# Four graph layers on one core: biases in a constant row, packed weight loads, reciprocal rows by DMA

## The diff under test

The x1, x2 and x3 tiles are 129 wide, with a constant 1 in the last column, and the transposes take columns 1 to 128 of them. The layer norm makes a row's sum zero, so column 0 is minus the sum of the others; weights are re-expressed by a matrix `lift` for that, and the freed weight row carries the biases of q, k, v, of layer L3 and the two rank-one terms of L1's logits. The second hg3 matmul goes, relu1 and c_qk2 become one instruction each, and xw1 is 256 wide in one bank. The host packs the weights, so six loads take the place of 21; the later setup moves from xT1(0) to s2_rows(0), its bias split from h1(0) to s0(0), with 8 steps in place of 16. The reciprocals are turned by one transpose of 8 columns, copied as 8 rows, and spread over the partitions by two DMAs. All places in PLAN are new.

```diff
 PLAN = {
-    "sync": [("load", -926), ("aside", 8981), ("store", 11940)],
+    "sync": [("load", 352), ("rs_in", 6788), ("aside", 8464), ("store", 10579)],
...
-    "xw1": [("a", "xw_sb"), ("a", "xw_sb")],
+    "xw1": [("a", "xw_sb")],
...
-        x1 = ring("x1", [T, D])
+        x1_all = sb("x1", [P, RING["x1"], T, D + 1])
+        x1 = lambda n: x1_all[:, n % RING["x1"]]
...
-                if n == 0:
-                    for dst, src in loads[W0_LOADS:]:
+                if n == WEIGHTS_AFTER:
+                    sp.wait_ge(sem("dve_setup"), 2)
+                    for dst, src in weight_loads:
                         sp.dma_start(dst, src).then_inc(sem("weights_loaded"), 16)
+
+            def rs_in(n):
+                sp.wait_ge(sem("rs_sb"), n + 1)
+                free(sp, "rs_row", n, "onT_sb")
+                for k in range(T):
+                    sp.dma_start(rs_row(n)[:, k * P:(k + 1) * P],
+                                 rs_turned(n)[k * HEADS:(k + 1) * HEADS].rearrange("h (a i) -> h a i", a=1)
+                                 .broadcast_to((HEADS, DK, P))).then_inc(sem(f"rs_in{n % RING['rs_row']}"), 16)
...
-                pe.wait_ge(sem("consts_ready"), 1)
-                pe.wait_ge(sem("w0_loaded"), 16 * W0_LOADS)
-                pe.transpose(ps[:, 0, 0:P], w_in[:, W0, :], ident[:, :])
-                pe.matmul(ps[:, 0, P:P + 2], w_in[:, W0, :], cols[:, A1:A2 + 1],
-                          start=True, stop=True).then_inc(sem("setup_pe"), 1)
+                pe.wait_ge(sem("w0_loaded"), 16)
+                pe.matmul(ps[:, 0, 0:2], first_w[:, W0], first_w[:, 0:2], start=True, stop=True)\
+                    .then_inc(sem("setup_pe"), 1)
...
+            def lifted(o, w, bias=None):
+
+                last = pe.matmul(o, lift[:, :], w, start=True, stop=(bias is None))
+                if bias is not None:
+                    last = pe.matmul(o, last_row[:, :], bias, start=False, stop=True)
+                return last
...
-                    last = pe.transpose(o[:, k * P:(k + 1) * P], src(n)[:, k, :], ident[:, :])
+                    last = pe.transpose(o[:, k * P:(k + 1) * P], src(n)[:, k, 1:D + 1], ident[:, :])
...
                 last.then_inc(sem("s2_ps"), 1)
+                if n == 0:
+                    setup_later()
...
-                pe.wait_ge(sem("rs_rep_ready"), n + 1)
-                for k in range(T):
-                    last = pe.transpose(o[:, k * P:(k + 1) * P], rs_rep(n)[:, k, :], ident[:, :])
-                last.then_inc(sem("rs_ps"), 1)
+                pe.wait_ge(sem("rsum2_ready"), n + 1)
+                pe.transpose(o[0:T * HEADS, 0:P], rsum2(n).rearrange("p t h -> p (t h)"), ident[:, :])\
+                    .then_inc(sem("rs_ps"), 1)
...
-                    pe.matmul(o[:, k * 2 * D:(k + 1) * 2 * D], xT3(n)[:, k * P:(k + 1) * P], hg_w[:, :],
-                              start=True, stop=False)
-                    last = pe.matmul(o[:, k * 2 * D:(k + 1) * 2 * D], ones_bf[:, :], hg_parts[:, :],
-                                     start=False, stop=True)
+                    last = pe.matmul(o[:, k * 2 * D:(k + 1) * 2 * D], xT3(n)[:, k * P:(k + 1) * P], hg_w[:, :],
+                                     start=True, stop=True)
...
-                nc.scalar.copy(rs_row(n), bank("rs_rows", n)[:, 0:N]).then_inc(sem("rs_sb"), 1)
+                if n >= RING["rs_row"]:
+                    act.wait_ge(sem(f"rs_in{n % RING['rs_row']}"), 16 * T * (n // RING["rs_row"]))
+                rows = slice(0, T * HEADS)
+                nc.scalar.copy(rs_turned(n)[rows, :], bank("rs_rows", n)[rows, 0:P]).then_inc(sem("rs_sb"), 1)
...
-                for k in range(T):
-                    last = nc.scalar.activation(relu(n)[:, k, :], bank("z1", n)[:, k * N:(k + 1) * N], ACT.Relu,
-                                                bias=xw1(n)[:, k, D:D + 1], scale=(1.0 - SLOPE) / SLOPE)
-                last.then_inc(sem("relu_ready"), 1)
+                nc.scalar.activation(relu(n).rearrange("p t n -> p (t n)"), bank("z1", n), ACT.Relu,
+                                     scale=(1.0 - SLOPE) / SLOPE).then_inc(sem("relu_ready"), 1)
...
-                nc.scalar.activation(qT(n), o[:, 0:N], ACT.Identity, bias=cols[:, BQS:BQS + 1], scale=SCALE)
-                nc.scalar.activation(kT(n), o[:, N:2 * N], ACT.Identity, bias=cols[:, BK:BK + 1])\
-                    .then_inc(sem("qk_sb"), 1)
+                nc.scalar.copy(qkT(n).rearrange("p a n -> p (a n)"), bank("qk2", n)).then_inc(sem("qk_sb"), 1)
...
             def onT2(n):
                 dve.wait_ge(sem("agg_ps2"), n * HEADS + HEADS)
-                dve.wait_ge(sem("rs_sb"), n + 1)
+                dve.wait_ge(sem(f"rs_in{n % RING['rs_row']}"), 16 * T * (n // RING["rs_row"] + 1))
...
-            def rs_rep_(n):
-                pool.wait_ge(sem("rsum2_ready"), n + 1)
-                free(pool, "rs_row", n, "rs_ps")
-                nc.gpsimd.tensor_copy(rs_rep(n).rearrange("p t (h d) -> p (t h) d", h=HEADS),
-                                      rsum2(n).rearrange("p t (h a) -> p (t h) a", a=1)
-                                      .to_broadcast([P, T * HEADS, DK])).then_inc(sem("rs_rep_ready"), 1)
```

More of the change, by code:

```diff
@@ L56 @@
 FIRST_BANK = {"a": 0, "b": 4}
+WEIGHTS_AFTER = 0
 PSUM_USES = {
@@ L138, in build @@
         minus_half = sb("minus_half", [P, T])
[L139 to L144, removed]
+        lift = sb("lift", [P, P])
+        last_row = sb("last_row", [P, P])
+        first_w = sb("first_w", [P, 2 * D + 2])
+        l1_w = sb("l1_w", [P, 4 * D + 2])
+        l2_w = sb("l2_w", [P, 4 * D])
+        l3_w = sb("l3_w", [P, 2 * D])
+        bias_rows = sb("bias_rows", [P, 5 * D])
+        bo_row = sb("bo_row", [P, D])
+        w0_w = first_w[:, 0:D + 2]
+        l1_part = sb("l1_part", [P, 2, P])
+        ax_row = sb("ax_row", [P, P])
+        g_part = sb("g_part", [P, P])
         M1 = sb("M1", [P, P])
[L146 to L149, removed]
+        xw_w = sb("xw_w", [P, 2 * D])
+        qkv_w = sb("qkv_w", [P, 3 * D])
         hg_w = sb("hg_w", [P, 2 * D])
-        hg_bias = sb("hg_bias", [P, 2 * D])
-        ones_row = sb("ones_row", [P, P])
         ones_bf = sb("ones_bf", [P, P], BF16)
         bo_parts = sb("bo_parts", [P, D], BF16)
-        hg_parts = sb("hg_parts", [P, 2 * D], BF16)
-        low_parts = sb("low_parts", [P, 3, 2 * D], BF16)
+        low_parts = sb("low_parts", [P, 3, D], BF16)
         excess_col = sb("excess_col", [P, B])
@@ L234, in build @@
         out_v = out.rearrange("b (t p) d -> b p t d", p=P)
[L235 to L250, removed]
-        ]
-        W0_LOADS = 3
-        WEIGHTS_LOADED = 16 * (len(loads) - W0_LOADS)
+        W0 = slice(D + 2, 2 * D + 2)
+        W1L, A12T, W_12, L1A1, L1A2 = (slice(0, D), slice(D, 2 * D), slice(2 * D, 4 * D), slice(4 * D, 4 * D + 1),
+                                       slice(4 * D + 1, 4 * D + 2))
+        WQKV, WO = slice(0, 3 * D), slice(3 * D, 4 * D)
+        WLT, WGLT = slice(0, D), slice(D, 2 * D)
+        weight_loads = [
+            (l1_w[:, :], t["l1_w"]), (l2_w[:, :], t["l2_w"]), (l3_w[:, :], t["l3_w"]),
+            (bias_rows[0:1, :], t["bias_rows"][:, 0:5 * D]),
+            (bo_row[:, :], t["bias_rows"][:, 5 * D:6 * D].broadcast_to((P, D))),
+        ]
+        WEIGHTS_LOADED = 16 * len(weight_loads)
         spare = [p2_all[:, k].rearrange("p t h n -> p (t h n)") for k in range(RING["p2"])]
@@ L263, in part @@
                                                        **dict(zip(names, shape)))
-        rel_w = part(0, 0, [2, 2 * D])
+        rel_w = part(2, 0, [3, 2 * D])
+        rel_in = part(2, 768, [9, P])
+        rel_row = part(4, 1280, [1, 2 * D])
         rel_adj = adj_in(0)
@@ L329, in store @@
                 sp.dma_start(out_v[n], x4(n)).then_inc(sem(f"stored{n % RING['x4']}"), 16)
-            for dst, src in loads[:W0_LOADS]:
-                sp.dma_start(dst, src).then_inc(sem("w0_loaded"), 16)
-            run("sync", {"load": load, "aside": aside, "store": store})
+            sp.dma_start(first_w[:, :], t["first_w"]).then_inc(sem("w0_loaded"), 16)
+            run("sync", {"load": load, "rs_in": rs_in, "aside": aside, "store": store})
             for s in range(RING["x4"]):
@@ L338, in _ @@
             with if_relations(sp):
-                for k, w in enumerate(rel_weights):
-                    sp.dma_start(w_in[:, k, :], w).then_inc(sem("rel_w_loaded"), 16)
+                sp.dma_start(rel_in, t["rel_w"].rearrange("k p d -> p k d")).then_inc(sem("rel_w_loaded"), 16)
+                sp.dma_start(rel_row[:, 0, :], t["bias_rows"][:, 3 * D:5 * D].broadcast_to((P, 2 * D)))\
+                    .then_inc(sem("rel_w_loaded"), 16)
                 with sp.Fori(0, B) as g:
@@ L368, in setup_later @@
+            def lifted(o, w, bias=None):
[3 more added lines that the diff above has]
+                return last
             def setup_later():
+                pe.wait_ge(sem("consts_ready"), 2)
```

(167 more changed lines are left out.)

93 lines of the change are left out of this document (31 added, 62 removed), and 32 rows, old and new, of tables (PLAN, RING).

## The program it belongs to

```python
def L0(h, adj, W, a):                    # attention, additive scores
    Wh = einsum('bnf,of->bno', h, W)
    e = leaky_relu((Wh @ a1)[:, :, None] + (Wh @ a2)[:, None, :], 0.2)
    return softmax(where(adj == 0, -inf, e)) @ Wh
def L1(feat, adj, W, a_1, a_2, a_12, W_1, W_2):
    h = feat @ W
    logits = swapaxes(h @ a_1, 1, 2) + h @ a_2 + (h @ a_12) @ swapaxes(h, 1, 2)
    att = softmax(where(adj > 0, leaky_relu(logits, 0.2), -9e15))
    return elu(feat @ W_1 + (att @ feat) @ W_2)
def L2(x, adj, Wq, bq, Wk, bk, Wv, bv, Wo, bo):   # 4 heads of 32
    q, k, v = heads(x @ Wq + bq), heads(x @ Wk + bk), heads(x @ Wv + bv)
    attn = softmax(where(adj | eye, q @ k.T / sqrt(32), min))
    return relu(unheads(attn @ v) @ Wo + bo)
def L3(node, adj, W_loop, Wg_loop, b_loop, bg_loop, ...):
    h = node @ W_loop.T; g = h @ Wg_loop.T
    return relu((adj.T == 1) @ ((h + b_loop) * sigmoid(g + bg_loop)) + ...)  # ... needs adj entries over 1
for L in (L0, L1, L2, L3):
    x = layernorm(x + L(x, adj, ...))
```

## Baseline

| what | value |
|---|---|
| median of 3 runs | 539.88 us (538.61 to 540.08) |
| the profiled execution's own time | 539.37 us |
| its span | 537.3 us |
| TensorE matmul busy | 489.8 us, 91% |
| ScalarE, VectorE, GpSimd busy | 447.0, 409.0, 327.5 us |
| TensorE, ScalarE, VectorE, GpSimd busy between 200 and 300 us | 99.63, 94.18, 85.54, 68.84 us |
| TensorE busy in 0 to 20 us, and in 520 to 537 us | 4.05 us, 3.89 us |
| x_in load, from issue to landing | 2.1 us |
| DMA engines' mean busy share between 200 and 300 us | 0.19 |

### One profiled run, no edit

The page is one execution under the profiler, slowest core; times in us unless marked ns, Lnnn a source line. Parts: engine busy times, 40 slices in busy tenths (PEclk is TensorE's granted clock), DMA queues, the critical chain, the costliest instruction groups (busy, mean ns, idle before and its releaser), DMA issues. The chain is left out here.

```text
span 537.3 us, 14238 instructions
## 1 busy us (share of the span) xinstructions
PE 489.8 (91%) x3986; PEld 417.2 (78%) x4017; DVE 409.0 (76%) x1563; ACT 447.0 (83%) x1327; POOL 327.5 (61%) x714
## 2 busy tenths in 40 slices
PE   1485899999999999999999999999999999999880
PEld 1364678888898888888888888888888888888660
DVE  0547888888888888888888889888888888666641
ACT  1233799999999999999999999999999999899740
POOL 1041446656766666666777766666667777665573
PEclk9999899999999999999999999999999999999996
DMA  4321111111211111212121211122222100000111
GB/s 103 112 78 41 40 41 41 51 50 51 60 54 38 39 52 60 62 60 61 60 61 60 57 35 44 47 61 60 60 60 60 32 21 21 22 21 22 41 30 39
DMA packets 38428, 27.01 MB, mean 50 GB/s; under 512 B 3792, under 2 KB 38352, under 8 KB 38352
## 3 DMA queue, kind: packets, MB, share of 16 engines
q1 hardware_dynamic: 38352, 26.10, 16.2%
HBM read 17.70 MB, written 8.39 MB: 49 GB/s over the span
## 5 line engine op out<-in xcount | busy, mean ns | idle before, releaser
L1157 POOL TENSOR_SCALAR x<-y,minus_mean,rstd 128x128 f32<-128x128 f32 x256 | 129.3, 515 | 8.1 <-issue 6.8
L1132 POOL TENSOR_SCALAR ve<-stats 128x2 f32<-128x2 f32 x128 | 24.5, 192 | 173.6 <-DVE stats L877 166.7
L753 ACT ACTIVATE p<-p,nmax 128x256 f32<-128x256 f32 x256 | 127.2, 510 | 0.3 <-DVE nmax L966 0.3
L966 DVE CUSTOM_DVE_ANT_0 p<-ps,neg 128x256 f32<-128x256 f32 x256 | 90.8, 420 | 32.5 <-PE ps L509 32.5
L1139 POOL TENSOR_TENSOR rstd<-ve,minus_half 128x2 f32<-128x2 f32 x128 | 96.3, 752 | 0.0
L762 ACT COPY p2T<-ps 128x512 f32<-128x512 f32 x128 | 69.0, 602 | 12.6 <-PE ps L520 12.6
L520 PE MATMUL ps<-ident,p 128*128 128x128 f32 x512 | 66.4, 273 | 0.6 <-ACT p L753 0.6
L520 PEld LDWEIGHTS ps<-ident,p 128*128 128x128 f32 x512 | 57.7, 141 | 0.9 <-issue 0.8
L877 DVE BATCH_NORM_STATS2 stats<-y 128x6 f32<-128x256 f32 x128 | 49.3, 420 | 2.4
L753 ACT ACTIVATION_READ_ACCUMULATOR p<-p,nmax 128x1 f32 x256 | 51.0, 199 | 0.0
L659 ACT COPY xT<-ps 128x256 f32<-128x256 f32 x96 | 35.9, 375 | 12.6 <-PE ps L392 10.8
(11 more groups left out here) (133 smaller groups left out, 1222.8 us busy)
## 6 DMA issues: line engine op xcount, KB each, us to landing
adj_in<-in_adj_dram SPq DMA_DIRECT2D x32, 256.0 KB, 2.7
xT<-in_xT_dram SPq DMA_DIRECT2D x32, 128.0 KB, 2.6
x_in<-in_x_dram SPq DMA_DIRECT2D x32, 128.0 KB, 2.1
x_aside<-x SPq DMA_DIRECT2D x32, 128.0 KB, 2.0
out_dram<-x SPq DMA_DIRECT2D x32, 128.0 KB, 2.1
w_in<-in_L_gnn_W_dram SPq DMA_DIRECT2D x4, 64.0 KB, 2.2
cols<-in_L_gnn_a_dram SPq DMA_DIRECT2D x4, 0.5 KB, 2.0
w_in<-in_L_gnn_a_dram SPq DMA_DIRECT2D x1, 64.0 KB, 2.3
```

The costliest lines, as they stand in the source:

```text
L753: last = nc.scalar.activation(p2(n)[:, k, a, :], p2(n)[:, k, a, :], ACT.Exp, bias=nmax2(n)[:, k, a:a + 1], scale=-1.0, accum_out=sum2(n)[: ...
L966: last = nc.vector.tensor_tensor_reduce(p2(n)[:, k, a, :], bank("sc2", n, a)[:, k * N:(k + 1) * N], neg2(n)[:, k, :], -1.0, HIGHEST, ALU.a ...
L1157: last = nc.gpsimd.tensor_scalar(dst[:, k, :], y_t[layer](n)[:, k, :], minus_mean[layer](n)[:, k:k + 1], rstd[layer](n)[:, k:k + 1], ALU.a ...
```

## On the chip

New time over old: 0.9729, so faster.

The changed kernel took 525.19 us (median of 4 runs, 523.09 to 525.70) against 539.98 us before (4 runs): a ratio of 0.9729 with a 95% interval of 0.9700 to 0.9759, 14.8 us less. The profiled execution took 525.70 us, with a span of 523.9 us.

A forecast was written before the change was run, and what follows sets the result against it. TensorE was taken to set the pace in the steady part: about 0.34 us a graph over 32 graphs gives about 11 us, the start 7 us, so 539.9 - 11 - 7 is about 522 us, range 513 to 533.

The forecast's parts named there:

- Two bias matmuls: Each graph's hg3 step on TensorE: dropping two bias matmuls of 0.11 us each was to save 0.22 us a graph.
- One reciprocal transpose fewer: Each graph's reciprocal step on TensorE: one transpose left of two, costing 0.31 us together, was to save 0.11 to 0.15 us.
- ScalarE and GpSimd don't become the bound: Steady part: ScalarE loses two instructions a graph and GpSimd its copy, so neither was to become the bound.
- The DMAs take some 2 us and are hidden: Between rs_in and onT2: the new DMAs were to take some 2 us, like an x_in load, hidden within most of a round.
- The tail stays: End of the kernel: claimed to stay as it was, with no term in the sum.
- The start gives 7 us: Kernel start: the load wait, later setup and z1's wait overlap in part, so 7 us of 15 were counted as gain.
- list of 15 us: Kernel start: second graph's load wait 5.28 us, later setup on TensorE 5.2 us, z1's wait for VectorE 4.91 us.
- The new order of steps: Each graph's round: named as a possible source of a 0.5 us wait on TensorE, which would eat the 0.34 us gain.
- The strongest way to a slower time: New order or held agg2 PSUM bank adds 0.5 us a round; about 545 us without start gain; chance of slower 0.04.

## Looking back

### Why the prediction was right, and where it was not

The forecast was 522 us with a range of 513 to 533; 525.19 us was measured. The main cause of the 14.8 us is what it named: TensorE sets the round of each graph, and work was taken off it. The round went from 14.75 to 14.37 us, 12.2 us for 32 graphs. The start gave 8.2 us more, and the DMAs of the last graph took 7.0 us back: 13.4 us of the profiled span. The forecast had 11, 7 and nothing for the three, so its number stands as close as it does because a step that it had wrong, the last one, is partly offset by two terms that it put too low.

- **Two bias matmuls, 0.22 us a graph: right.** With them put back alone, as products with zeros, the kernel took 532.75 us, 7.6 us more, and its round 14.60 us.
- **One reciprocal transpose fewer, 0.11 to 0.15 us a graph: right.** With the former way put back for all graphs (GpSimd spreads the reciprocals, two transposes turn them, no DMA) the round was 14.50 us, 0.13 us more. Together the two explain 0.36 of the 0.38 us. But the kernel with the former way took 523.96 us: what the transpose brought, the DMAs that replace it took back.
- **ScalarE and GpSimd don't become the bound: right.** TensorE was busy for all of 200 to 300 us, ScalarE for 90.38 us, GpSimd for 66.97 us.
- **The DMAs take some 2 us and are hidden: this step failed, in its price and in the last graph.** It took the price of an x_in load (2.1 us) for a transfer inside SBUF that reads 8 rows and writes 128 partitions. In the drain that transfer ran at mostly 20 to 26 GB/s, and VectorE could start over 6 us after the last issue. In the middle it was hidden: issued at 202.34 us, used at 211.64 us. In the last graph nothing was left to stand before it, so VectorE waited 3.79 us and TensorE 3.13 us.
- **The tail stays: wrong.** It grew by 3.7 us. After that wait the granted clock of TensorE fell to 0.5, and five groups on the last graphs' chain took 4 us longer. With the DMAs taken from the last graph alone the kernel took 518.58 us, both the wait and the fall of the clock were gone, and the drain was 7.0 us shorter. That is more than the 3 us between forecast and result.
- **The start gives 7 us: size nearly right, reason partly wrong.** It won 8.2 us up to the ninth graph's projection, and a start can differ by some 2 us from one execution to another. The later setup was to move into idle time. It did, but the idle time was no longer free: with packed loads the second graph could have started at 11.31 us, as it did when the setup was put back at its former place, with 521.45 us for the kernel. At its new place the setup took 8.3 us against 5.6 us, held the second graph until 19.52 us, and had it start 1.4 us later than before the change. What did win, by the traces: the 4.9 us wait for VectorE's bias steps went, and the loads' idle time was filled once, by the setup or by a graph. The forecast's list of 15 us counts that one gap twice, at about 5 us each; the 7 us that it kept for the overlap cover this. No run put the 21 loads or the 16 bias steps back, so how the start's gain divides between them is not shown.
- **The new order of steps: no danger, and no gain.** The strongest way to a slower time was a new wait in each round, by the order or by a PSUM bank held for the DMA's rows. None came. The new code without the DMAs took 523.58 us in the old order and 523.96 us in the new one.

The Trainium skill, "TensorE: Matmul & The Clock Gate", section "HAM oscillation — how this bites in real kernels", tells of waits for a DMA between bursts of matmuls after which the next burst runs at the lower clock. The trace agrees, with a short delay: TensorE waited 3.13 us until 499.58 us, its next groups kept their pace, and from 501.21 us on groups took 2.04 and 2.05 us that take 1.10 and 1.13 us in the kernel without the wait.

The old code in the new order took 597.37 us with a round of 16.29 us. A wait of 0.79 us ahead of a step that this run had moved is part of it; the rest was not traced to its cause. Nor was it tried what a faster spread of the rows over the partitions would give.

### What to carry to other kernels

When one engine is busy all the time in the steady part, price a change by the distance between starts on that engine, times the count: here 0.34 us a graph were forecast, and 0.38 came. Judge a DMA that replaces work of that engine twice, in the round where it hides and in the last round where nothing hides it, and price it by a transfer of the same kind, not by a load from HBM. Moving setup into an idle gap wins nothing if the same change closes the gap.

### What the runs showed of the hardware

- A pair of transfers inside SBUF, 64 KB each, from 4 partitions to 128, moved mostly 20 to 26 GB/s with about a fifth of the DMA engines' time busy. A graph's other transfers suffered beside them: the median from issue to landing of the adjacency load went from 2.7 to 6.7 us, of the xT load from 2.6 to 4.7 us. In the new order without these transfers the two were 2.9 and 2.7 us, so it was not the order. No wait of TensorE came of it between 200 and 300 us.
- The traffic in the stretch of the last graph's DMAs, from the changed kernel's DMA view between 492.9 and 496 us:

```profile
GB/s 20 20 26 20 20 26 20 13 26 20 26 26 13 20 26 20 26 26 13 20 26 20 26 26 7 26 26 20 26 26 7 26 20 26 26 20 26 53 60 60
DMA packets 153, 0.08 MB, mean 25 GB/s; under 512 B 4, under 2 KB 153, under 8 KB 153
```

- A wait of 3.13 us on TensorE was followed by the lower clock to the end of the kernel, 4 us on top of the wait. The kernel before has such a place in its start: after the wait of 4.91 us for VectorE's bias steps, 0.50 was granted, and z1's group of four records took 1.91 us, where it takes 1.03 us in the middle.

```profile
54.30:56.40 2.10, 2.04 (x5) 1.61 (x6) 1.93 (x6) 1.65 (x4) 0.47 (x3) 0.50 0.00 0
```

- GpSimd's normalising step took 462 ns in place of 515 ns in the changed kernel, whose output rows are 129 wide and which has no reciprocal copy in GpSimd's queue. Wide rows alone don't do it: with the copy back, the step took 482 ns in the new order and 534 ns in the old one. Nor does the missing copy alone: with only the two bias matmuls put back it took 480 ns. The cause stays open.
